# Attention scores and row maxima: another order of the matmuls within a unit

**Profile.** The page is one execution under the profiler, slowest core; times in us unless marked ns, Lnnn a source line. Parts: engine busy times, 40 slices in busy tenths (PEclk is TensorE's granted clock), DMA queues, the critical chain, the costliest instruction groups (busy, mean ns, idle before and its releaser), DMA issues. The chain is left out here.

```text
span 1979.6 us, 41448 instructions
## 1 busy us (share of the span) xinstructions
PE 1731.9 (87%) x15392; PEld 739.3 (37%) x15393; DVE 1579.0 (80%) x2306; ACT 1404.2 (71%) x2685; POOL 366.1 (18%) x591
## 2 busy tenths in 40 slices
PE   7798999999999999999999999997566538999991
PEld 5341222222222222222222222221455437888881
DVE  6588999999999999999999999992788744444446
ACT  4457999999999999998999999996111214444440
POOL 6650101011011010110101101000033332222220
PEclk9898999999999999999999999999766659999995
DMA  7665122112112112122212221101744212222217
GB/s 211 190 182 153 44 45 45 44 42 47 45 39 51 41 38 54 35 44 49 41 45 42 48 45 37 31 17 62 260 149 148 75 65 71 63 64 63 64 56 259
DMA packets 106594, 153.48 MB, mean 78 GB/s; under 512 B 23343, under 2 KB 72628, under 8 KB 106424
## 3 DMA queue, kind: packets, MB, share of 16 engines
q1 hardware_dynamic: 95672, 130.12, 25.1%
q0 software_dynamic: 6528, 16.89, 2.4%
q10 hardware_dynamic: 4224, 4.19, 0.6%
HBM read 90.32 MB, written 61.08 MB: 76 GB/s over the span
## 5 line engine op out<-in xcount | busy, mean ns | idle before, releaser
L585 DVE TENSOR_REDUCE a_negmax<-a_mps 128x1 f32<-128x1024 f32 x1024 | 1175.1, 1216 | 97.4 <-PE a_mps L443 96.5
L733 ACT ACTIVATE a_p<-a_ring 128x512 f32<-128x512 f32 x2048 | 1104.9, 598 | 69.4 <-PE a_ring L465 54.4
L478 PE MATMUL a_ring<-a_p,a_v 128*32 128x256 f32 x8192 | 656.7, 392 | 18.9 <-ACT a_oT L698 18.9
L465 PE MATMUL a_ring<-a_q,a_k 51*128 51x512 bf16 x2048 | 637.8, 384 | 17.9 <-DMA a_q<-a_mparts 12.5
L443 PE MATMUL a_mps<-a_k,a_q 48*128 48x512 bf16 x2048 | 630.6, 384 | 12.5 <-DMA a_v<-v_quads 9.3
L478 PEld LDWEIGHTS a_ring<-a_p,a_v 128*32 128x32 f32 x8192 | 163.7, 108 | 428.2 <-issue 250.1
L465 PEld LDWEIGHTS a_ring<-a_q,a_k 51*128 51x128 bf16 x2048 | 127.5, 94 | 474.7 <-ACT a_p L733 400.2
L377 POOL TENSOR_TENSOR a_mparts<-a_mrow,a_unit 16x128 bf16<-16x128 f32 x64 | 28.6, 448 | 1072.6 <-ACT a_mrow L690 1072.6
L1347 DVE TENSOR_SCALAR e_relu<-e_hps 128x512 f32<-128x512 f32 x73 | 50.5, 692 | 143.8 <-PE e_hps L1279 143.8
L1279 PE MATMUL e_hps<-e_xT,e_w 128*128 128x128 f32 x1168 | 148.5, 281 | 14.3 <-issue 13.1
L1279 PEld LDWEIGHTS e_hps<-e_xT,e_w 128*128 128x128 f32 x1168 | 137.4, 193 | 37.0 <-issue 33.0
(11 more groups left out here) (189 smaller groups left out, 1210.5 us busy)
## 6 DMA issues: line engine op xcount, KB each, us to landing
o_quads<-a_oT SPq DMA_DIRECT2D x32, 512.0 KB, 2.6
m_o<-o_quads SPq DMA_DIRECT2D x8, 2048.0 KB, 10.1
a_k<-k_parts SPq DMA_DIRECT2D x384, 32.0 KB
a_q<-q_parts SPq DMA_DIRECT2D x384, 32.0 KB
e_x<-x_rows SPq DMA_DIRECT2D x76, 129.5 KB, 2.1
v_quads<-p_vaug SPq DMA_DIRECT2D x8, 1024.0 KB, 5.8
a_v<-v_quads SPq DMA_DIRECT2D x32, 256.0 KB
c_yk<-y_pairs SPq DMA_DIRECT2D x8, 1024.0 KB, 7.5
```

The lines of the kernel that those rows point to most:

```text
L465: pe.matmul(eps[e % 3][:], ks[q % NBUF][rows, f // 2, u % ST * P:(u % ST + 1) * P], qs[q % NBUF][rows, u // ST, f // 2, :], start=True, st ...
L478: last = pe.matmul(ops[32 * f:32 * f + VW, cols], vs[q % NBUF][:, i, (f // 2) * VW:(f // 2 + 1) * VW], probs[u % NPROB][:, f, cols], start ...
L585: dve.tensor_reduce(negmax[m % NMAX][:, col:col + 1], mps[i % 2][:], AX.X, ALU.max, negate=True).then_inc(mtaken[i % 2], 1)
L733: act.activation(probs[w % NPROB][:, f, :], eps[e % 3][:], ACT.Exp).then_inc(edone, 1)
```

**Old kernel.**

- time, median of 3 runs: 1981.78 us (1980.34 to 1984.13)
- profiled execution: time, span: 1981.37 us, 1979.6 us
- PE (TensorE) busy: 1731.9 us, 87%
- DVE (VectorE) busy: 1579.0 us, 80%
- ACT (ScalarE) busy: 1404.2 us, 71%
- reduces of maxima, DVE: 1024, 1175.1 us, mean 1216 ns
- exponentials, ACT: 2048, 1104.9 us, mean 598 ns
- scores, PE: 2048, 637.8 us, mean 384 ns
- halves of maxima, PE: 2048, 630.6 us, mean 384 ns
- product with V, PE: 8192, 656.7 us, mean 392 ns

**Reference program.**

```python
q = q * scaling
scores = jnp.einsum('bhtd,bhsd->bhts', q, k)          # 4 x 32 heads, 1024 x 1024
attn_w = jax.nn.softmax(scores.astype(jnp.float32), axis=-1)
aw = attn_w.reshape(Bsz, H, 2, Tt, Tt)
aw = aw[:, :, 0] - lam * aw[:, :, 1]
attn = jnp.einsum('bhts,bhsd->bhtd', aw, v)
```

**Change tried.** The four scores of a unit are made in the order 0, 1, 2, 3 of the heads in place of 0, 2, 1, 3, so that two neighbours lie in opposite row groups (the group is `f % 2`). The halves of the items, one after each score before, come in twos after the second and the fourth score: first the first half of both items, then the second half of both.

```diff
-F_ORDER = (0, 2, 1, 3)
+F_ORDER = (0, 1, 2, 3)
...
                 for n in range(4):
                     score(q, u, n)
-                    if len(items) > n // 2:
-                        max_half(items[n // 2], n % 2)
+                    if n % 2 == 1:
+                        for i in items:
+                            max_half(i, n // 2)
                     if n == 2 and u % ST == TURN_UNIT:
...
                     if n % 2 == 1 and w >= LAG:
                         product(w - LAG, n // 2)
```

**Outcome.** Slower: a run takes 58.8% more time than it did.

The changed kernel took 3150.33 us (median of 3 runs, 3129.49 to 3159.7) against 1981.78 us, a ratio of 1.588 with a 95% interval of 1.583 to 1.593: 1169 us slower. The direction and the loss of the overlap between the two engines were as forecast, but the time lies far above the range of 2700 to 2960 us.

A forecast was written before the change was run, and what follows sets the result against it. The prediction took the two-tile pipeline between TensorE and VectorE to set the pace: 1.67 us more a unit over 490 units is 818 us, plus some 10 us for turning the maxima, on 1982 us. It forecast 2810 us, 2700 to 2960.

The forecast's parts named there:

- The order makes both tiles complete together and ends the overlap: In the two-tile pipeline of TensorE and VectorE, both tiles complete together, adding 1.67 us a unit over 490 units: 818 us.
- The rival, that TensorE refills a tile early enough behind the first reduce: VectorE stays at 1.14 us a tile and the time at 1982 us; chance of the same time 0.02.
- A unit at 2.4 GHz takes 4.01 us: From one VectorE start to the next, reduces, TensorE's restart and its exposed matmuls sum to 4.01 us, against 2.34.
- Turning the maxima falls into the exposed part too, some 10 us in all: Turning the row maxima is no longer hidden behind other work and adds some 10 us in all.
- Nothing else moves, and scores still overlap in pairs: Scores still overlap in pairs of opposite row groups, ScalarE's work fits in the waits, the rest does not move.
- A stretch in which TensorE was busy for 41% was granted 0.96 of the clock, so 2.4 GHz is taken for the stage: TensorE's clock was taken as 2.4 GHz despite its new idle time, from one stretch 41% busy granted 0.96.
- At 1.2 GHz in a part of the stage a unit would grow by up to 1.5 us, and that sets the top of the range: At 1.2 GHz in part of the stage a unit's sum grows by up to 1.5 us, setting the range's top.
- pieces of about a microsecond: TensorE's idle time in the changed stage was forecast to come in pieces of about a microsecond.

**Why the time came out far above a forecast that had the handover right and the clock wrong.**

The main cause is how the two PSUM tiles of row maxima are handed over between TensorE and VectorE. Before, TensorE completed one tile per half unit, and VectorE reduced it while the other was filled: 2.34 us a unit. The change gives both tiles their first half, and then both their second. Both come to VectorE together, one reduce reads a whole tile, and TensorE took its matmuls in the order of the program (the product began 0.32 us after the first half that had waited for the second reduce, not before), so the two engines take turns: 3.94 us a unit at the full clock. Over the 490 units that carry maxima, 1.60 us more each is 784 us; a run in which TensorE's clock was held up gave 789 us. With the new order of the maxima alone the kernel took 3537.6 us; with the new order of the scores, and each tile of maxima completed before the next was begun, 2196.5 us: the loss is in the order of the maxima. In the Trainium skill, the page "Trainium Kernel Development and Optimization", section Best Practices, reads consistent bubbles as a possible sign that SBUF or PSUM ran out; the trace agrees in part, with a bubble of 1.59 us ahead of a pair of reduces at the full clock. It is the order that uses up the two tiles here, not their number alone: with the same two tiles completed one after the other, and the new order of the scores, a unit took 2.66 us.

Point by point:

- *The order makes both tiles complete together and ends the overlap.* Right. VectorE's idle time ahead of the reduces went from 97 to 1243 us. With reduces of 512 columns in place of 1024 (which leaves out half of the keys), 1.07 us shorter a pair, the unit fell by 1.06 us. The rival, that TensorE refills a tile early enough behind the first reduce, did not show: VectorE waited 1.59 us in a unit even at the full clock.
- *A unit at 2.4 GHz takes 4.01 us.* Right within 2%: 3.94. The terms, forecast and measured: reduces and restart of TensorE 2.46 and 2.41, half of a maximum 0.31 and 0.32, product 0.57 and 0.57, pair of scores 0.23 and 0.22, second halves until VectorE starts 0.44 and 0.42. (The distance of two reduces, taken as 1.14 us, is 1.13 by the row: 13.67 us for twelve, the last of 1.22.)
- *Turning the maxima falls into the exposed part too, some 10 us in all.* Right in kind, too small. Once in eight units VectorE waits 2.23 us in place of 1.59, here in the run with the wait filled:

```profile
1026.62 2.36 DVE L587 TENSOR_REDUCE a_negmax<-a_mps 128x1 f32<-128x1024 f32 x2 [2.23 <-PE a_mps L444]
...
1058.83 2.36 DVE L587 TENSOR_REDUCE a_negmax<-a_mps 128x1 f32<-128x1024 f32 x2 [2.23 <-PE a_mps L444]
```

  About 60 times 0.64 us is 38 us, as an estimate. So it is in part luck that 784 lies so near to 789: the 2.34 us of the kernel before are a mean that holds such a turning, and the like mean of the filled run is 32.21 / 8 = 4.03 us, 1.68 more a unit, which over 490 units would be about 825 us. What made up the difference to 789 is not worked out.
- *Nothing else moves, and scores still overlap in pairs.* Right: the two scores of a pair take 0.39 us together, ScalarE's exponentials last 596 ns (598 before), and from the start of the last reduce to the end it is 643 us (641 before).
- *A stretch in which TensorE was busy for 41% was granted 0.96 of the clock, so 2.4 GHz is taken for the stage.* This step failed. The granted clock in the stage was 0.62, 76% of the time at 1.2 GHz, and a unit at that clock takes 5.03 us. With 71% of 490 units at 1.09 us more, the clock costs about 380 us; filling the wait with repeated matmuls gave back 376 us (3150 to 2774). The row (1400 to 1408 us of the kernel before) was read as evidence that the clock holds at such a load, when it was only the stretch ahead of a fall. The next stretch shows it, with 0.50:

```profile
1408.00:1416.00 8.00, 1.94 (x8) 1.57 (x8) 7.52 (x18) 3.00 (x5) 0.00 (x0) 0.50 1.09 354
```

- *At 1.2 GHz in a part of the stage a unit would grow by up to 1.5 us, and that sets the top of the range.* Too timid in its use. The growth was 1.09 us a unit, less than allowed, but the top of 2960 us left room for about three units in ten at the low clock ((2960 - 2810) / 1.09 = 138 of 490), and seven in ten ran there.

The clock is the second stage of one cause. TensorE's waits at the full clock are short (0.43 and 0.74 us, where pieces of about a microsecond were forecast) but come in every unit, and it was busy for 70% of such a stretch before the clock fell. With the wait filled it was busy for 90%, and with the short reduces, which add no matmul, for 93%, and the clock stayed at 1.00. Both put less idle time and more matmuls into a microsecond, so these runs do not tell which of the two the clock goes by. In the Trainium skill, the page "TensorE: Matmul & The Clock Gate", section "A second HAM failure mode: psum-queue depth-cycling", tells of a kernel that pauses often and briefly between groups of matmuls as it goes round PSUM banks, and whose clock swings between the two levels. This trace agrees: waits of at most 0.74 us on PSUM tiles, and a clock that is 0.50 up to 1432 us, 1.00 until 1442 us and 0.50 again from 1444 us.

So of 1169 us, about 789 are the handover at the full clock and about 380 the low clock, which was gone once the handover's wait was filled.

**What to carry to other kernels.**

Where two buffers go between two engines, complete them one after the other; the same matmuls in an order that completed both at once made two buffers work like one here (3.94 us a unit in place of 2.34). When a change makes TensorE wait in every round, work out the round at both levels of its clock, and put the low one well inside the range: look in the trace for a stretch with a like pattern that lasts, not for one short row that happens to be at the full clock. A cheap test of whether the clock is part of a loss is to fill the wait with repeats of a matmul already there; where the time falls by more work, it was.

**What the runs showed of the hardware that was not expected.**

- The clock did not come back just because TensorE looked busy. In all six kernels it fell to 0.50 between 144 and 156 us, where the stage begins. The kernel before got it back within some 8 us:

```profile
152.00:156.00 4.00, 4.00 (x27) 0.66 (x23) 3.22 (x4) 2.48 (x5) 0.00 (x0) 0.50 0.96 311
...
160.00:168.00 8.00, 8.00 (x88) 2.08 (x86) 7.71 (x8) 7.60 (x15) 1.73 (x4) 1.00 0.02 4
```

  With the wait filled it was at 1.00 from 168 us on. With the new order of the maxima alone it never came back in the stage, 2680 us (160 to 2840) in which the engine was busy for 92% of the time by the records. The fall there is the one that the kernel before has too; what that kernel lost is the coming back. With the new order of the scores, and each tile of maxima completed before the next, it was at 0.50 until about 265 us although the engine was busy for 100% of the time, and then at 1.00 for the rest of the stage. What let it rise there, and not in the other run, these runs do not show.
- A kernel with 1960 more matmuls of 512 columns took 2774 us, 376 us less than the same kernel without them.
